# Per-engine orders, per-head exponentials on ScalarE and squares on ScalarE in a two-layer decoder

## The chip, the cores and the metric

One Trainium2 chip, one of its cores. The metric is the device time of one execution in microseconds (us); lower is better.

## What is computed

The input x holds 32 sequences of 128 tokens with 128 channels, the context 32 sequences of 77 tokens. Six sublayers follow one another, each with a residual and a layer norm behind it:

```
x = _layernorm(x + _L0_attn_ref(x, ...))             # causal attention, 16 heads of 8, ALiBi bias
x = _layernorm(x + _L0_xattn_ref(x, ctx, ctx, ...))  # cross attention onto 77 context tokens
x = _layernorm(x + _L0_ffn_ref(x, ...))              # 8 experts with GELU, the best 2 per token
x = _layernorm(x + _L1_attn_ref(x, ...))             # linear attention, elu(.) + 1
x = _layernorm(x + _L1_xattn_ref(ctx, ctx, x, ...))  # 5 sampled context places per head
x = _layernorm(x + _L1_ffn_ref(x, ...))              # spiking layer
```

The two pieces that the change rewrites are the softmax of the cross attention and the hidden layer of the spiking layer:

```
attn = jnp.einsum('bhqd,bhkd->bhqk', q, k) * SCALE
attn = jax.nn.softmax(attn, axis=-1)
...
h = jnp.square(jax.nn.relu(jnp.einsum('bsd,fd->bsf', x, W_fc)))
y = jnp.einsum('bsf,df->bsd', h, W_proj)
```

## The kernel before, in words

The 32 sequences are worked in 8 groups of four (`B = 4`, so 512 tokens). A group passes two halves: half "x" (`first` in every engine's block) is layer 0, half "y" (`second`) is layer 1. `run` (line 218) interleaves the x half of group n with the y half of group n-1. So there is one x half alone at the start (a prologue, 13 to 188 us of the profile), then seven fused periods of some 230 us, then one y half alone (the epilogue, from 1808 us).

The x half has three stages. Stage a1 is causal attention, stage a2 cross attention, each of 22 steps (`NATT`), stage m is the experts in 18 steps. An attention step i works on several chunks at once, a chunk being four heads of one sequence: POOL masks the keys of chunk i+2 (L841), TensorE makes the scores of chunk i ("S", a product into PSUM bank 0 or 1 in turn), VectorE treats the scores of chunk i-1, ScalarE exponentiates chunk i-2 in place in the SBUF buffer `Pq` (L699), TensorE transposes chunk i-4 ("PT", bank 2, L503), ScalarE copies that to SBUF (L688), and TensorE multiplies chunk i-5 by the values ("PV", L459). After each four chunks ScalarE copies PV out in four pieces (L715), VectorE divides by the row sums (L984, L985), TensorE applies the output weights. In a2 VectorE's treatment is two instructions: the maximum of each row and head (L976, 128x308 from PSUM), then scores minus maximum into `Pq` (L977), which also empties the bank:

```
link(g, dve.tensor_reduce(mx[:, k % 4, :], src, AX, ALU.max))
dve.tensor_tensor(Pq[:, k % 4, :, 0:nk], src, bc(mx[:, k % 4, :], nk), ALU.subtract)\
   .then_inc(em(name), 1)
```

TensorE may write the scores of chunk i only when the bank of chunk i-2 is empty. In the y half the sampled attention has 17 "head" steps: DMA spreads rows, VectorE compares them with key numbers (L1268, "hit"), TensorE gathers with 60 small matmuls, VectorE weights the result (L1175, twice), POOL adds pairs (L894); four "score" and "mix" pairs on VectorE with an exponential on ScalarE between them (L773) finish it. Its sample places are four "place" steps on VectorE (`sample_places`). The spiking layer makes h6 (four products, ReLU on ScalarE at L779, squares on VectorE at L1283), then y6 and five spike steps on VectorE.

Each engine takes its instructions in one written order and stops at the first wait. Before the change `schedule` makes a single list, `ORDER`, with the y steps (`after`) and table steps (`beside`) put behind x steps, and all five engines follow that list. `moments` and `normalize` of the two halves share the small tiles `mv`, `vare` and `rs`; with one common list their uses can't overlap.

Of the kernel before, what the change touches and what calls it, by code (L numbers as in the profile page):

```python
# [35 lines left out]
CHAIN = (55, 75)  # L36
# [99 lines left out]
def schedule():  # L136

    after = {  # L140
# [6 lines left out]
        ("a2", 7): [("head", 5)], ("a2", 8): [("head", 6), ("mix", 0)], ("a2", 9): [("head", 7)],  # L147
        ("a2", 11): [("head", 8)], ("a2", 12): [("head", 9), ("score", 1)], ("a2", 13): [("head", 10)],
        ("a2", 14): [("mix", 1)], ("a2", 15): [("head", 11)], ("a2", 16): [("head", 12)],
        ("a2", 18): [("head", 13), ("score", 2)], ("a2", 19): [("mix", 2)], ("a2", 20): [("head", 14)],  # L150
        ("a2", LAST): [("head", 15)],
        "xT2": [("head", 16)], ("m", 0): [("score", 3)], ("m", 1): [("mix", 3)], ("m", 3): ["c5T"],
        ("m", 4): ["y5", "norm5"], ("m", 5): ["norm5b"], ("m", 6): ["xT5"], ("m", 7): ["h6"],
        ("m", 8): ["square", "y6", ("spikes", 0), ("spikes", 1)], ("m", 9): [("spikes", 2)],
        ("m", 10): [("spikes", 3)], ("m", 12): [("spikes", 4)], ("m", 13): ["out"],
    }
    beside = {
        "gates": ["gate_exp", "gate_shares"], ("m", 1): [("tab", 0)], ("m", 6): [("tab", 1)], ("m", 7): [("tab", 2)],
        ("m", 11): [("tab", 3)],
    }  # L160
    steps = ["load", "xT0", "prep1"] + [("a1", i) for i in range(NATT)]
    steps += ["kv2", "xT1", "prep2"] + [("a2", i) for i in range(NATT)]
    steps += ["xT2", "gates"] + [("m", i) for i in range(2 * NE + 2)] + ["end"]
    order = []
    for x in steps:
        order += [("x", x)] + [("x", b) for b in beside.get(x, [])] + [("y", y) for y in after.get(x, [])]
    return order


ORDER = schedule()  # L170


def decoder(nc, a, out):
    NB = a["x"].shape[0]
    G = NB // B
    with ExitStack() as ctx:  # L176
# [25 lines left out]
        def product_read(g, name):  # L202

            return turn(g, name, 2)
# [13 lines left out]
        def run(eng, first, second):  # L218

            def both(gx, gy):  # L220
                for half, step in ORDER:
# [49 lines left out]
        masked = sb("masked", [P, NB])  # L271
# [35 lines left out]
        mv = sb("mv", [P, B, 2])  # L307
        pause = sb("pause", [P, 1])
        vare = sb("vare", [P, B])
        rs = sb("rs", [P, B])  # L310
# [27 lines left out]

        e4, t4, k4 = area(0, [2, T]), area(2 * T, [2, T]), area(4 * T, [B, D])
# [23 lines left out]
        max_ready = signal("row_maxima_ready", NCHUNK)  # L363
        shifted = signal("scores_shifted", NCHUNK)
        probs = signal("probabilities_ready", 2 * NCHUNK)
# [34 lines left out]
        def _(sp):  # L400
# [52 lines left out]
            run(sp, first, second)  # L453
# [3 lines left out]
        def _(pe):  # L457
# [25 lines left out]
            def attention(g, s, i):  # L483
# [198 lines left out]
            run(pe, first, second)  # L682

        @block.scalar
        def _(act):
# [4 lines left out]
            def attention(g, s, i):  # L690
                nk = (P, NKEY)[s - 1]
                if 2 <= i < NCHUNK + 2:

                    k = i - 2
                    if s == 1:
                        act.wait_ge(shifted.sem, shifted.at(g, k + 1))
                    else:
                        act.wait_ge(em(("S", s, k)), product_read(g, ("S", s, k)))
                    act.activation(Pq[:, k % 4, :, 0:nk], Pq[:, k % 4, :, 0:nk], ACT.Exp).then_inc(probs.sem, 1)  # L699
# [52 lines left out]
            def second(g, step):  # L752
# [30 lines left out]
            run(act, first, second)  # L783

        @block.gpsimd
        def _(pool):
# [42 lines left out]
            def inverse_deviation(g, var, done, n):  # L829
# [15 lines left out]
            def first(g, step):  # L845
# [15 lines left out]
                elif step[0] in ("a1", "a2"):  # L861
# [13 lines left out]
                    if i == LAST:  # L875
                        inverse_deviation(g, var_ready, rs_ready, s)
                elif step == "end":
                    inverse_deviation(g, var_ready, rs_ready, 3)

            def second(g, step):  # L880
                if step in ("norm4b", "norm5b", "out"):
                    inverse_deviation(g, var2_ready, rs2_ready, {"norm4b": 1, "norm5b": 2, "out": 3}[step])
# [16 lines left out]
            run(pool, first, second)  # L899

        @block.vector
        def _(dve):
# [38 lines left out]
            def moments(g, src, done, n):  # L941
# [5 lines left out]
                for b in range(B):  # L947
                    m = dve.bn_aggr(mv[:, b, :], stats[:, b, :])  # L948
                m.then_inc(done.sem, 1)

            def normalize(g, src, dst, ready, scaled, n):

                dve.wait_ge(scaled.sem, scaled.at(g, 2 * n))
                for b in range(B):
# [4 lines left out]
            def attention(g, s, i):  # L959
                nk = (P, NKEY)[s - 1]  # L960
                if 1 <= i < NCHUNK + 1:
# [4 lines left out]
                    if k >= 4:  # L966
                        dve.wait_ge(wr(("PT", s, k - 4)), product_done(g, ("PT", s, k - 4)))
# [256 lines left out]
            def second(g, step):  # L1224
# [66 lines left out]
            run(dve, first, second)  # L1291
# [73 lines left out]
```

## Time and profile before

| what | value |
|---|---|
| median of 3 runs | 1969.22 us (1968.28 to 1971.03) |
| the profiled execution | 1952.85 us, its span 1951.0 us |
| busy share of the span | TensorE 81%, VectorE 72%, ScalarE 34%, POOL 33% |
| mean granted TensorE clock | 0.898 |

The span runs from the first to the last instruction; 1.85 us lie around it. "Idle before" is what an engine waited ahead of an instruction, and the name behind the arrow is what ended that wait. PEld is TensorE's weight load. A clock of 1.00 is TensorE's 2.4 GHz level, 0.50 its 1.2 GHz level; a mean between them is a mix of the two.

### The profile page before, as it was taken

Reading aid. Unit: us, or ns where it says so; the run is one execution under the profiler, and the core shown is the slowest. Engines: PE = TensorE matmul, PEld = TensorE weight load, DVE = VectorE, ACT = ScalarE, POOL = GpSimd, SP = SyncE. Lnnn points to the kernel's source line nnn. Section 1 sums busy time; section 2 is a strip of 40 time slices with the busy share of each in tenths; the row PEclk is TensorE's granted clock in tenths of the full one; section 3 lists DMA queues with packets and bytes.
Section 4 is the critical chain, followed back from the end, with each engine's and each line's share of the span. In section 5 each row is a group of like instructions: output and inputs, shape, how many; then the busy total and the mean of one; then the engine's idle time right before and its main releaser. Section 6 shows DMA issues by size and latency. Waiting matters only on the chain. (4 is left out here: it accounts for less than half of the span.)

```text
span 1951.0 us, 38505 instructions
## 1 busy us (share of the span) xinstructions
PE 1589.1 (81%) x15488; PEld 1231.8 (63%) x15488; DVE 1406.8 (72%) x3223; ACT 668.6 (34%) x1367; POOL 641.3 (33%) x914
## 2 busy tenths in 40 slices
PE   6779877997879979798798987899787987879353
PEld 4656667666666657676585666766576765767242
DVE  4534878678786778767786687867878677876585
ACT  4433422434233433334333343243423343333100
POOL 7301633034420544106431164304442063410031
PEclk9889978999789978899898998899878997989756
DMA  6000021000310012000220002100031001200040
GB/s 201 1 1 1 1 79 61 1 15 1 96 44 1 15 34 88 18 1 15 61 78 1 15 1 88 52 1 15 15 90 35 1 15 36 86 18 7 0 138 6
DMA packets 27558, 69.94 MB, mean 36 GB/s; under 512 B 3160, under 2 KB 14456, under 8 KB 27000
## 3 DMA queue, kind: packets, MB, share of 16 engines
q1 hardware_dynamic: 27384, 67.49, 11.3%
q8 instruction: 125, 2.05, 0.4%
q14 instruction: 49, 0.40, 0.1%
HBM read 64.73 MB, written 2.75 MB: 35 GB/s over the span
## 5 line engine op out<-in xcount | busy, mean ns | idle before, releaser
L459 PE MATMUL ps<-KM,qT 128*128 128x308 f32 (+1 forms) x512 | 244.0, 569 | 64.3 <-DVE Pq L977 37.2
L459 PE MATMUL ps<-pt,VM 96*128 96x128 f32 (+1 forms) x2048 | 290.5, 290 | 4.1 <-issue 4.1
L459 PEld LDWEIGHTS ps<-pt,VM 96*128 96x128 f32 (+1 forms) x2048 | 268.2, 205 | 7.6 <-issue 5.5
L894 POOL TENSOR_TENSOR scratch<-scratch 128x160 f32<-128x160 f32 x256 | 144.5, 578 | 383.0 <-DVE scratch L1175 382.2
L831 POOL TENSOR_TENSOR vare<-mv,power 128x4 f32<-128x4 f32 x48 | 9.7, 202 | 775.8 <-DVE mv L948 775.8
L459 PE MATMUL ps<-xT,w_fc 128*128 128x512 f32 x512 | 241.9, 611 | 25.2 <-ACT hT L750 25.2
L459 PEld LDWEIGHTS ps<-w_proj,hT 128*128 128x128 f32 x2048 | 235.9, 192 | 16.3 <-issue 16.3
L699 ACT ACTIVATE Pq<-Pq 128x512 f32<-128x512 f32 (+1 forms) x256 | 140.1, 547 | 304.3 <-POOL Pq L868 159.5
L459 PEld LDWEIGHTS ps<-tab,hit 80*128 80x128 bf16 x7680 | 215.0, 98 | 39.8 <-DVE hit L1268 22.5
L459 PE MATMUL ps<-tab,hit 80*128 80x32 bf16 x7680 | 216.6, 180 | 27.6 <-DVE hit L1268 20.3
L459 PE MATMUL ps<-w_proj,hT 128*128 128x128 f32 x2048 | 237.8, 275 | 0.0
L841 POOL TENSOR_TENSOR KM<-kT,early 128x512 f32<-128x512 f32 (+1 forms) x256 | 227.3, 897 | 16.8 <-PE ps L459 10.6
L750 ACT ACTIVATE hT<-ps 128x512 f32<-128x512 f32 x256 | 151.3, 597 | 233.2 <-PE ps L459 233.0
L503 PEld LDWEIGHTS ps<-early,Pq 128*77 128x77 f32 (+1 forms) x1024 | 128.6, 150 | 138.7 <-ACT Pq L699 70.7
L688 ACT COPY pt<-ps 128x512 f32<-128x512 f32 (+1 forms) x256 | 148.4, 580 | 187.2 <-PE ps L503 185.5
L503 PE MATMUL ps<-early,Pq 128*77 128x128 f32 (+1 forms) x1024 | 165.2, 286 | 53.9 <-ACT pt L688 39.3
L868 POOL TENSOR_TENSOR Pq<-Pq,mx 128x512 f32<-128x512 f32 x128 | 139.4, 1089 | 116.9 <-DVE mx L973 116.8
L459 PEld LDWEIGHTS ps<-xT,w_fc 128*128 128x128 f32 x512 | 86.9, 194 | 141.4 <-ACT hT L750 100.9
L459 PEld LDWEIGHTS ps<-KM,qT 128*128 128x128 f32 x512 | 86.7, 206 | 107.2 <-issue 65.3
L1175 DVE TENSOR_TENSOR scratch<-ps,w 128x320 f32<-128x320 f32 x256 | 117.1, 482 | 44.9 <-PE ps L459 44.6
L1078 DVE SCALAR_TENSOR_TENSOR xb<-ps,gw,xb 128x128 f32<-128x128 f32 x224 | 63.0, 344 | 95.0 <-PE ps L459 94.8
L1268 DVE TENSOR_SCALAR hit<-hit,keys 80x2560 bf16<-80x2560 bf16 x128 | 121.5, 949 | 9.0 <-DMA hit<-u_rows 8.9
(158 smaller groups left out, 2156.4 us busy)
## 6 DMA issues: line engine op xcount, KB each, us to landing
hit<-u_rows SPq DMA_DIRECT2D x128, 400.0 KB, 3.5
xin<-in_x_dram SPq DMA_DIRECT2D x8, 256.0 KB, 3.0
w_fc<-in_L_ffn_fc_w_dram SPq DMA_DIRECT2D x1, 2048.0 KB, 17.6
out_dram<-xs SPq DMA_DIRECT2D x16, 128.0 KB, 1.8
late<-in_late_dram SPq DMA_DIRECT2D x1, 1453.0 KB, 11.1
ctxin<-in_ctx_dram SPq DMA_DIRECT2D x8, 154.0 KB
hT<-in_mask_BxS_if_dram SPq DMA_DIRECT2D x1, 1232.0 KB, 13.0
bias<-in_c_bias_dram SPq DMA_DIRECT2D x1, 1024.0 KB, 8.0
```

The costliest lines, as they stand in the source:

```text
L459: return pe.matmul(o, lhsT, rhs, start=start, stop=stop)
L503: m = pe.transpose(ap(("PT", s, k))[0:nk, n * P:(n + 1) * P], Pq[:, k % 4, n, 0:nk], ident[:, :])
L688: act.copy(dst, ap(name) if src is None else src).then_inc(em(name), 1)
L699: act.activation(Pq[:, k % 4, :, 0:nk], Pq[:, k % 4, :, 0:nk], ACT.Exp).then_inc(probs.sem, 1)
L750: act.activation(hT[:, e % 2, c, :], ap(name), ACT.Gelu).then_inc(em(name), 1)
L831: pool.tensor_tensor(vare[:, :], mv[:, :, 1], power[:, 1, :], ALU.add).then_inc(done.sem, 1)
L841: pool.tensor_tensor(KM[:, i % 4, :, 0:nk], spread_rows(kT[:, b * nk:(b + 1) * nk], HC), headmask[:, c * HC:(c + 1) * HC].unsqueeze(2).bro ...
L868: pool.tensor_tensor(Pq[:, k % 4, :, :], Pq[:, k % 4, :, :], mx[:, k % 4, :].unsqueeze(2).broadcast_to([P, HC, P]), ALU.subtract)\
L894: pool.tensor_tensor(kvs[:, h % HH, 2 * p:2 * p + 2, :, :].rearrange("q b n e -> q (b n) e"), gwt[:, k % 4, :, :, 0, :].rearrange("q b n e ...
L1078: m = dve.scalar_tensor_tensor(out=ys[:, b, :], in0=ap(name)[:, b * P:(b + 1) * P], scalar=gw[:, b, e:e + 1], in1=(ys if e else xs)[:, b, ...
L1175: dve.tensor_tensor(gwt[:, k % 4, :, :, :, :].rearrange("q t n s e -> q t (n s) e"), src, bc(w, 2 * E), ALU.mult).then_inc(em(name), 1)
L1268: dve.tensor_scalar(rows, rows, keyrow[0:NR, 0:1], None, ALU.is_equal)\
```

## The change

Four edits go together. (1) Each engine gets an order of its own: `order_of(engine)` reads a table `BEHIND[engine]` that says behind which x step each y step stands; `run` takes the engine's name. (2) In a2 VectorE makes only the negated maximum; ScalarE makes the exponentials straight from PSUM, one instruction of 77 columns per head with the negated maximum as bias, and it is now ScalarE that empties the score bank. (3) The four squares move from VectorE to ScalarE, behind the four ReLUs. (4) `mv`, `vare`, `rs` exist once per half, and `masked` moves into scratch.

```diff
-ORDER = schedule()
+def order_of(engine):
+    steps, beside = schedule()
+    after = BEHIND[engine]
+    order = []
+    for x in steps:
+        for own in [x] + beside.get(x, []):
+            order.append(("x", own))
+            order += [("x" if step[0] == "tab" else "y", step) for step in after.get(own, [])]
+    return order
+BEHIND = {
...
+    "pe": {
+        "prep1": ["xT3"], ("a1", 1): ["kv4"], ("a1", 2): ["kvsum"], ("a1", 4): ["nd"], ("a1", 9): ["y4"],
+        ("a1", 12): ["xT4"], ("a1", 13): ["q5", "off"], ("a1", 21): ["uT", ("head", 0)], ("a2", 1): [("head", 1)],
+        ("a2", 2): [("head", 2)], ("a2", 4): [("head", 3)], ("a2", 5): [("head", 4)], ("a2", 6): [("head", 5)],
+        ("a2", 7): [("head", 6)], ("a2", 8): [("head", 7), ("head", 8)], ("a2", 9): [("head", 9)], ("a2", 11): [
+           ("head", 10)], ("a2", 12): [("head", 11)], ("a2", 13): [("head", 12)], ("a2", 16): [("head", 13)],
+        ("a2", 20): [("head", 14)], ("a2", 21): [("head", 15)], "gate_exp": [("head", 16)], ("m", 1): [("tab", 0)],
+        ("m", 5): ["c5T", ("tab", 1), "y5"], ("m", 7): ["xT5"], ("m", 8): ["h6"], ("m", 10): [("tab", 2), "y6"],
+        ("m", 12): [("tab", 3)],
+    },
+    "act": {
+        "prep1": ["xT3", "kv4"], ("a1", 12): ["xT4", "q5"], ("a1", 20): ["uT"], ("a2", 8): [("mix", 0)],
+        ("a2", 13): [("mix", 1)], ("a2", 21): [("mix", 2)], ("m", 3): [("mix", 3)], ("m", 5): ["c5T"], ("m", 7): [
+           "xT5"], ("m", 8): ["h6", "square"],
+    },
...
+    "dve": {
+        "load": ["xT3"], ("a1", 2): ["elu"], ("a1", 3): ["kvmask"], ("a1", 5): [("ratio", 0)], ("a1", 8): [
+           ("ratio", 1)], ("a1", 10): ["norm4"], ("a1", 11): ["norm4b"], ("a1", 14): ["scale5", ("place", 0)],
+        ("a1", 16): [("place", 1)], ("a1", 19): [("place", 2), ("place", 3)], "prep2": [("head", 0)], ("a2", 2): [
+           ("head", 1)], ("a2", 3): [("head", 2)], ("a2", 4): [("head", 3)], ("a2", 5): [("head", 4)], ("a2", 6): [
+           ("head", 5)], ("a2", 7): [("score", 0)], ("a2", 8): [("head", 6), ("head", 7), ("head", 8)], ("a2", 10): [
+           ("mix", 0)], ("a2", 11): [("head", 9), ("score", 1)], ("a2", 12): [("head", 10)], ("a2", 13): [
+           ("head", 11)], ("a2", 14): [("head", 12)], ("a2", 15): [("mix", 1)], ("a2", 17): [("score", 2)],
+        ("a2", 19): [("head", 13), ("head", 14)], "xT2": [("head", 15)], "gate_exp": [("mix", 2)], ("m", 1): [
+           ("head", 16)], ("m", 2): [("score", 3), ("mix", 3)], ("m", 3): [("tab", 0)], ("m", 4): ["norm5"],
+        ("m", 6): ["norm5b", ("tab", 1)], ("m", 9): [("tab", 2), ("spikes", 0)], ("m", 10): [("spikes", 1)],
+        ("m", 11): [("spikes", 2), ("spikes", 3), ("spikes", 4)], ("m", 14): ["out", ("tab", 3)],
+    },
...
-                    pe.wait_ge(probs.sem, probs.at(g, (s - 1) * NCHUNK + k + 1))
+                    if s == 1:
+                        pe.wait_ge(probs.sem, probs.at(g, k + 1))
+                    else:
+                        pe.wait_ge(em(("S", s, k)), product_read(g, ("S", s, k)))
...
-                        act.wait_ge(em(("S", s, k)), product_read(g, ("S", s, k)))
-                    act.activation(Pq[:, k % 4, :, 0:nk], Pq[:, k % 4, :, 0:nk], ACT.Exp).then_inc(probs.sem, 1)
+                        name = ("S", s, k)
+                        if k >= 4:
+                            act.wait_ge(wr(("PT", s, k - 4)), product_done(g, ("PT", s, k - 4)))
+                        act.wait_ge(max_ready.sem, max_ready.at(g, NCHUNK + k + 1))
+                        for n in range(HC):
+                            m = act.activation(Pq[:, k % 4, n, 0:nk], ap(name)[:, n * nk:(n + 1) * nk], ACT.Exp,
+                                               bias=mx[:, k % 4, n:n + 1])
+                        m.then_inc(em(name), 1)
...
+                elif step == "square":
+                    for c in range(NF):
+                        act.wait_ge(em(("h6", c)), product_read(g, ("h6", c)))
+                        act.activation(h6[:, c, :], h6[:, c, :], ACT.Square).then_inc(h6_ready.sem, 1)
...
-                        link(g, dve.tensor_reduce(mx[:, k % 4, :], src, AX, ALU.max))
-                        dve.tensor_tensor(Pq[:, k % 4, :, 0:nk], src, bc(mx[:, k % 4, :], nk), ALU.subtract)\
-                           .then_inc(em(name), 1)
+                        dve.tensor_reduce(mx[:, k % 4, :], src, AX, ALU.max, negate=True)\
+                           .then_inc(max_ready.sem, 1)
...
-                elif step == "square":
-                    for c in range(NF):
-                        dve.wait_ge(em(("h6", c)), product_read(g, ("h6", c)))
-                        dve.tensor_tensor(h6[:, c, :], h6[:, c, :], h6[:, c, :], ALU.mult).then_inc(h6_ready.sem, 1)
```

In SyncE's and POOL's tables the y steps keep their own succession too. SyncE's x steps are only the loads and it has "out" behind them as before, so its queue is the same list of DMAs. POOL's head steps stand later against its masking of keys (head 1 to 3 behind step 5 of a2, where head 1 stood behind step 1). Some moves that the text behind speaks of: on VectorE "place" 2 and 3 go from steps 16 and 18 of a1 to 19, "mix" 2 goes from step 19 of a2 to behind the gates, and "head" 14 from step 20 to step 19; on ScalarE "mix" 3 goes from step 1 of m to step 3; on TensorE "xT3" (the transposes at the y half's start) goes from step 1 of a1 to before step 0, and the gather of "head" 16 from before the gate product to behind it.

## Rows read from the trace of the kernel before

**Rows 1.** the page: span and busy time of each engine
```profile
span 1951.0 us, 38505 instructions
...
PE 1589.1 (81%) x15488; PEld 1231.8 (63%) x15488; DVE 1406.8 (72%) x3223; ACT 668.6 (34%) x1367; POOL 641.3 (33%) x914
```
**Rows 2.** per stretch: length, busy of PE, PEld, DVE, ACT, POOL, clock, DMA
```profile
73.20:125.00 51.80, 41.33 (x248) 32.84 (x248) 24.67 (x65) 21.89 (x53) 10.80 (x18) 0.84 0.00 1
...
885.30:962.00 76.70, 59.36 (x334) 43.17 (x333) 62.11 (x121) 33.40 (x71) 47.35 (x58) 0.92 0.08 23
962.00:1040.00 78.00, 65.73 (x1208) 58.99 (x1208) 66.20 (x148) 22.93 (x56) 29.20 (x51) 0.88 0.21 65
1040.00:1113.90 73.90, 69.76 (x397) 49.47 (x396) 47.57 (x136) 27.39 (x44) 2.43 (x4) 1.00 0.04 10
...
1808.00:1951.00 143.00, 60.16 (x1088) 49.00 (x1088) 91.03 (x208) 11.29 (x23) 29.65 (x42) 0.59 0.17 49
```
**Rows 3.** TensorE's waits, 962 to 1040 us: total, times, longest
```profile
PE ps L459 <- DVE Pq L977: 4.8, 4, 1.8
PE ps L464 <- DVE xs L955: 3.1, 1, 3.1
PE ps L459 <- DVE oT L985: 2.8, 1, 2.8
```
**Rows 4.** groups by shape: busy us, mean ns | idle before
```profile
L750 ACT ACTIVATE hT<-ps 128x512 f32<-128x512 f32 x256 | 151.3, 597 | 233.2 <-PE ps L459 233.0
...
L977 DVE TENSOR_TENSOR Pq<-ps,mx 128x308 f32<-128x308 f32 x128 | 61.4, 480 | 4.4
...
L699 ACT ACTIVATE Pq<-Pq 128x308 f32<-128x308 f32 x128 | 59.3, 464 | 144.6 <-DVE Pq L977 144.4
...
L1283 DVE TENSOR_TENSOR scratch<-scratch 128x512 f32<-128x512 f32 x32 | 20.2, 687 | 6.5 <-ACT scratch L779 6.3
...
L726 ACT ACTIVATE kT<-ps,early 128x512 f32<-128x512 f32 x8 | 5.5, 688 | 11.9 <-PE ps L459 11.9
```
**Rows 5.** timeline of TensorE, fused cross attention: start, us, engine, line
```profile
979.26 0.68 PE L459 MATMUL ps<-KM,qT 128*128 128x308 f32 x2
...
982.61 0.77 PE L459 MATMUL ps<-KM,qT 128*128 128x308 f32 x2
```
**Rows 6.** timeline of ScalarE in the fused causal attention
```profile
895.97 0.65 ACT L764 ACTIVATE scratch<-ps 128x512 f32<-128x512 f32 x1
...
896.46 0.65 ACT L765 ACTIVATE scratch<-ps 128x512 f32<-128x512 f32 x1
...
913.46 1.08 ACT L715 COPY pv<-ps 64x128 f32<-64x128 f32 x4
```
**Rows 7.** timeline of the first group's cross attention
```profile
86.57 0.68 PE L459 MATMUL ps<-KM,qT 128*128 128x308 f32 x2
...
87.09 0.60 PE L503 MATMUL ps<-early,Pq 128*77 128x128 f32 x4
...
87.72 0.58 ACT L688 COPY pt<-ps 77x512 f32<-77x512 f32 x1 [0.90 <-PE ps L503]
...
88.42 0.69 PE L459 MATMUL ps<-KM,qT 128*128 128x308 f32 x2
```
**Rows 8.** timeline, end of the fused causal attention
```profile
944.16 1.09 PE L503 MATMUL ps<-early,Pq 128*128 128x128 f32 x4 [3.42 <-ACT pt L688]
...
952.07 0.95 DVE L984 RECIPROCAL rden<-pv 128x128 f32<-128x128 f32 x1 [2.11 <-ACT pv L715]
```
**Rows 9.** timeline, start of the fused expert stage
```profile
1042.26 1.98 PE L459 MATMUL ps<-xT,w_fc 128*128 128x512 f32 x4 [1.66 <-ACT hT L750]
...
1044.90 1.28 ACT L773 ACT_TABLE_LOAD   x1
...
1048.42 1.98 PE L459 MATMUL ps<-xT,w_fc 128*128 128x512 f32 x4 [1.60 <-ACT hT L750]
```
**Rows 10.** timeline of the last group's spiking layer
```profile
1929.58 3.84 PE L459 MATMUL ps<-late,scratch 128*128 128x128 f32 x32 [1.42 <-DVE scratch L1283]
```

More of the change, by code:

```diff
@@ L136, in schedule @@
 def schedule():
-    after = {
[6 rows of a table removed]
[L147 to L156, printed above, removed]
     beside = {
-        "gates": ["gate_exp", "gate_shares"], ("m", 1): [("tab", 0)], ("m", 6): [("tab", 1)], ("m", 7): [("tab", 2)],
-        ("m", 11): [("tab", 3)],
+        "gates": ["gate_exp", "gate_shares"],
     }
@@ L163, in schedule @@
     steps += ["xT2", "gates"] + [("m", i) for i in range(2 * NE + 2)] + ["end"]
+    return steps, beside
+def order_of(engine):
+    steps, beside = schedule()
+    after = BEHIND[engine]
     order = []
     for x in steps:
-        order += [("x", x)] + [("x", b) for b in beside.get(x, [])] + [("y", y) for y in after.get(x, [])]
-    return order
-ORDER = schedule()
+        for own in [x] + beside.get(x, []):
+            order.append(("x", own))
+            order += [("x" if step[0] == "tab" else "y", step) for step in after.get(own, [])]
+    return order
@@ new lines @@
+BEHIND = {
+    "sp": {
+        "load": ["xT3"], ("a1", 6): ["uT"], ("a1", 11): [("head", 0)], ("a2", 3): [("head", 1), ("head", 2)],
+        ("a2", 9): [("head", 3)], ("a2", 10): [("head", 4)], ("a2", 14): [("head", 5), ("head", 6), ("head", 7)],
+        ("a2", 15): [("head", 8)], ("a2", 18): [("head", 9)], ("a2", 19): [("head", 10)], "gate_shares": [
+           ("head", 11)], ("m", 13): [("head", 12), ("head", 13), ("head", 14), ("head", 15), "out"],
+    },
[5 rows of a table added]
+           ("head", 10)], ("a2", 12): [("head", 11)], ("a2", 13): [("head", 12)], ("a2", 16): [("head", 13)],
[8 more added lines that the diff above has]
+    },
+    "pool": {
+        ("a1", 1): ["xT3"], ("a1", 10): ["norm4b"], ("a1", 11): ["xT4"], ("a2", 5): [("head", 1), ("head", 2),
+           ("head", 3)], ("a2", 6): [("head", 4), ("head", 5)], ("a2", 9): [("head", 6), ("head", 7)], ("a2", 12): [
+           ("head", 8)], ("a2", 13): [("head", 9), ("head", 10)], ("a2", 14): [("head", 11)], ("a2", 15): [
+           ("head", 12)], ("a2", 19): [("head", 13)], ("a2", 21): [("head", 14)], "xT2": [("head", 15)], ("m", 3): [
+           ("head", 16)], ("m", 6): ["norm5b"], ("m", 16): ["out"],
+    },
+    "dve": {
[4 rows of a table added]
+           ("head", 5)], ("a2", 7): [("score", 0)], ("a2", 8): [("head", 6), ("head", 7), ("head", 8)], ("a2", 10): [
[5 more added lines that the diff above has]
+        ("m", 11): [("spikes", 2), ("spikes", 3), ("spikes", 4)], ("m", 14): ["out", ("tab", 3)],
+    },
+}
@@ L216, in ap, with run @@
             return ps[:, banks.bank(name), :]
-        def run(eng, first, second):
+        def run(eng, name, first, second):
+            order = order_of(name)
             def both(gx, gy):
-                for half, step in ORDER:
+                for half, step in order:
                     if half == "x" and gx is not None:
@@ L306, in decoder @@
         stats = sb("stats", [P, B, 6])
-        mv = sb("mv", [P, B, 2])
+        mv_of = {half: sb(f"mv_{half}", [P, B, 2]) for half in "xy"}
         pause = sb("pause", [P, 1])
-        vare = sb("vare", [P, B])
-        rs = sb("rs", [P, B])
+        vare_of = {half: sb(f"vare_{half}", [P, B]) for half in "xy"}
+        rs_of = {half: sb(f"rs_{half}", [P, B]) for half in "xy"}
         power = sb("power", [P, 2, B])
@@ L451, in second @@
                         sp.dma_start(group(out, g, P, b, B // 2), xs2[:, b:b + B // 2, :]).then_inc(stored.sem, 16)
-            run(sp, first, second)
+            run(sp, "sp", first, second)
             sp.wait_ge(stored.sem, stored.at((0, G - 1), 32))
@@ L681, in _ @@
             pe.wait_ge(w_loaded, 16 * NLOAD[0])
-            run(pe, first, second)
+            run(pe, "pe", first, second)
         @block.scalar
@@ L779, in second @@
                         act.activation(h6[:, c, :], ap(("h6", c)), ACT.Relu).then_inc(em(("h6", c)), 1)
+                elif step == "square":
+                    for c in range(NF):
+                        act.wait_ge(em(("h6", c)), product_read(g, ("h6", c)))
+                        act.activation(h6[:, c, :], h6[:, c, :], ACT.Square).then_inc(h6_ready.sem, 1)
             act.wait_ge(w_loaded, 16 * NLOAD[0])
             act.wait_ge(prepared, 3)
-            run(act, first, second)
+            run(act, "act", first, second)
         @block.gpsimd
@@ L827, in values, with inverse_deviation @@
                 m.then_inc(vm_ready.sem, 1)
-            def inverse_deviation(g, var, done, n):
+            def inverse_deviation(g, half, var, done, n):
+                mv, vare, rs = mv_of[half], vare_of[half], rs_of[half]
                 pool.wait_ge(var.sem, var.at(g, n))
@@ L897, in second @@
                                            ALU.add).then_inc(kvs_ready.sem, 1)
-            run(pool, first, second)
+            run(pool, "pool", first, second)
         @block.vector
@@ L1289, in second @@
                     assert links["y"] == CHAIN[1], links
-            run(dve, first, second)
+            run(dve, "dve", first, second)
 def constants():
```

23 lines of the change are left out of this document (14 added, 9 removed), and 6 rows, old and new, of the table after.

## The prediction

> **What bounds the kernel now.** I read the page first, for the engines' shares: TensorE is busy 81% of the span, VectorE 72%, ScalarE 34% [rows 1]. No engine is full, so the second view is the busy time by stretch [rows 2]. Of its rows the second to fourth are one fused period of 228.6 us, in the stages a1, a2 and m; the first is the same a2 without a y half beside it, the last is the epilogue. The reader is to see three different limits. In m TensorE works 69.8 of 73.9 us at a clock of 1.00: that stage is TensorE's, and VectorE's 47.6 us lie beneath it. In a2 TensorE has 65.7 and VectorE 66.2 of 78.0 us; neither is full, they wait for each other. In a1 they have 59.4 and 62.1 of 76.7 us. In a1 and a2 the clock is 0.92 and 0.88, so part of TensorE's busy time is work at 1.2 GHz behind its idle stretches. The third view, TensorE's waits inside the fused a2 [rows 3], names what can be had there: 4.8 us in four waits for VectorE's subtraction, 2.8 us for the last division, 3.1 us for the layer norm.
>
> **The sum goes against the profiled execution,** 1952.85 us; the median is 1969.22, that is 16.4 more, and I add those at the end. 0.2% (about 4 us) is what a measurement of this kernel can tell from no change.
>
> **Subtraction away, exponentials per head.** Per group VectorE loses 16 subtractions of 480 ns = 7.7 us; ScalarE loses 16 exponentials of 464 ns = 7.4 us and gains 64 of 77 columns [rows 4]. The price of one of these no row shows. From 512 columns (597 ns) to 128 (1.08 us for four, 0.26 alone) a column costs some 0.88 ns [rows 4, 6], which makes 216 ns for 77; a bias pointer adds 91 (688 against 597): 307 ns alone. Four of them last 4 x 0.307 = 1.23 us if nothing overlaps. Two independent ScalarE instructions start 0.49 us apart though each takes 0.65 [rows 6]; less 435 columns that is 0.11 us apart, so the low end is 3 x 0.11 + 0.31 = 0.64 us. Nearest are the four short copies: 1.08, less 51 columns each (0.18), plus up to four bias pointers (0.36), between 0.90 and 1.26. I take 1.05 us per chunk, 16.8 us per group for 7.4.
>
> Rows show the overlap only for other shapes. The Trainium skill, ScalarE: Activation LUTs, section What ACT_TABLE_LOAD costs, has an ACTIVATE with a bias pointer at 280 ns + 0.833 ns per column, 93 ns of which overlap back to back; for four of 77 columns that estimates 1.10 us, and the sum below would stay within 1 us per period.
>
> ScalarE has room (22.9 of 78.0 us busy); what counts is the chain. The score bank is now emptied by ScalarE, and ScalarE does this behind its copy of the last transposes. So there is a loop: transposes to copy 0.63 us, copy 0.58, exponentials 1.05, scores to transposes 0.52 [rows 7], handoffs 0.1: 2.9 us per step (2.5 to 3.1). Without a gather TensorE's step is 1.85 us from one score product to the next [rows 7], with one 3.35 us [rows 5]. In the fused a2 most steps have a gather and hide the loop. It shows where TensorE's new table has none or where ScalarE's four PV copies (1.08 us) come between: behind steps 4, 10, 12 and 14, 0.2 + 3 x 0.7 to 0.8 = 2.5 us. The term: -4.8 + 2.5 = **-2.3 us** per fused period.
>
> In the prologue's a2 there is no gather at all. Fourteen steps go from 1.85 to 2.9 us: +14.7, and as TensorE then idles a third of each step I add 3 us of lower clock: **+17.5 us once** (9 with the quick exponentials, 28 if TensorE falls to 1.2 GHz, where transposes and scores take about twice as long).
>
> **VectorE's list in a2.** "mix" 2 (2.9 us) and the last weights leave the stretch ahead of the layer norm for m, where VectorE has 26 us free, and "head" 14 goes before the division. The last division then starts when the PV copies are done: of the 2.8 us [rows 3] 1.7 go, and 0.5 us of waiting for a hit; the gather moved behind the gate product uncovers ScalarE's copy of xT2, +0.7. **-1.5 us.** The layer norm's 3.1 us stay.
>
> **Stage m.** Today ScalarE loads the exponential's table for "mix" 3 between the first two experts (1.28 us, and the GELU's again), and TensorE waits 1.60 us for the GELU behind it; another 1.66 us come from the gates [rows 9]. Behind step 3 the loads lie beneath an expert's output product: -1.5. The gate product comes one gather (1.66 us) sooner, less the 0.7 above: -1.0. The tables' and spikes' moves cost nothing, TensorE being the cover; if VectorE fell behind by more than its 26 us, bank 3 would be late. Together **-2.5 us.**
>
> **Squares.** VectorE loses 4 x 687 ns per group, ScalarE gains four, by the GELU's row 597 ns each [rows 4]. Fused, they lie beneath TensorE's next expert: 0. In the epilogue the first three squares of today overlap the ReLUs and TensorE waits 1.42 us at the end [rows 10]; behind the ReLUs four in a row take 2.4, so **+1.7 us once**. The Trainium skill, ScalarE: Activation LUTs, section Rules for kernel authors, says multiplications belong on VectorE; for these fp32 tiles our rows say 597 against 687 ns the other way, and the rule would change only this 1.7.
>
> **Stage a1.** The place steps stand ahead of the last chunks today: TensorE waits 3.42 us for the second to last transposes, and VectorE afterwards 2.11 us for the PV copies [rows 8]. VectorE is full between, so what moving "place" 2 and 3 behind all chunks gives is the 2.1 us of its own wait. The other moves (linear attention sooner, its norm later) I bound by 0 and by 4 us, a quarter of the 17.3 us in which TensorE does nothing there (76.7 less 59.4) [rows 2], and take 1.5; "xT3" ahead of the first scores costs up to 1.3 and I take 1.0. **-2.6 us.** The split of `mv`, `vare`, `rs` and the other DMA-free edits: 0, and no DMA queue is passed, since SyncE's own list is unchanged. POOL's later head steps cost nothing while a buffer of four weighted results is free; VectorE would stall at "weight" first.
>
> **Sum:** a period -2.3 - 1.5 - 2.5 - 2.6 = -8.9, seven of them -62.3; +17.5 + 1.7: -43.1. 1952.85 - 43.1 = 1909.8, with the 16.4: **1926 us**.
>
> **Rivals.**
> A, VectorE is what a period waits for all along: then its 7.7 us of subtraction and 2.9 us of moved mix go whole (10.6), with a1's 2.6 us and m's 2.5: -15.7 per period, 1969.2 - 110 + 19.2 = 1878 us. For it: VectorE's 66.2 us in a2 are the larger figure. Against it: TensorE's 65.7 stay, and only 8.1 us of waits name VectorE's subtraction, division and hit.
> B, the orders bring nothing and only the exponentials count: -2.3 per period, 1969.2 - 16.1 + 19.2 = 1972 us, no change. For it: every wait that a move takes away may come back at the next instruction of an engine whose own list is full. Against it: the table load in front of the second expert is plainly gone from that place.
> C, slower: the loop through ScalarE binds in the fused a2 too. The point is 3.35 us, TensorE's step with a gather; it is passed when four exponentials last over 1.5 us or TensorE, once idle, stays at 1.2 GHz and the loop's own products double (0.52 and 0.60 more: 4.0 us). Then 15 steps wait 0.65 to 1.05 us, some 13 us where the forecast has 2.5: a period changes by -8.9 + 10.5 = +1.6 and the prologue by 28, 1969.2 + 11 + 28 + 1.7 = 2010 us. For it: the clock of 0.84 in the prologue's a2, even without the loop [rows 2]. Against it: eleven of the sixteen steps with scores have a gather behind them.
> D, Square is not in the table set of the GELU: two loads of 1.28 us per group, by the same case of "mix" 3 a wait of 1.6 us [rows 9], 7 x 1.6 + 1.3: 1939 us. The Trainium skill, same page, section Table sets: the hidden batching unit, has cheap functions such as relu and copy in every set; the ReLUs of today's trace sit among GELUs without a load, Square has no row.
>
> **Chances.** Forecast 0.45, A 0.19, D 0.12, B 0.11, C 0.13. The range from 1877 to 1973 takes in A, D and B and leaves out C and what lies beyond A. Faster 0.78 (forecast, A, D and a little of B), same 0.08, slower 0.14.
>
> **What would show it.** L977 is gone from a2 and sixteen times four short exponentials stand at a pitch of 0.25 us or so; TensorE's waits in the fused a2 name ScalarE's exponentials, 2 to 3 us in all, at few places; the first group's a2 lasts near 70 us in place of 51.8; the fused m is near 71.5 us and a1 near 74; no table load stands at the squares. It is wrong if the fused a2 does not fall below 76 us, or if the prologue loses over 30 us.

## The result and the profile after

The changed kernel takes 1871.55 us (median of 4 runs, 1871.01 to 1873.56) against 1970.12 us for the kernel before: ratio 0.9502, 95% interval 0.9485 to 0.9518, 5% faster. The forecast was 1926, the range began at 1877; the time lies below it, and the gain is 98.6 us where 43 were forecast. The profiled execution took 1873.56 us. Of the page:

```profile
span 1871.7 us, 38855 instructions
...
PE 1597.7 (85%) x15488; PEld 1239.7 (66%) x15488; DVE 1331.1 (71%) x3063; ACT 743.9 (40%) x1783; POOL 648.4 (35%) x914
```

VectorE's busy time fell from 1406.8 to 1331.1 us, ScalarE's rose from 668.6 to 743.9, TensorE's is about what it was [rows 1]. By stretch (same columns as [rows 2]): the first group's cross attention, then a1, a2 and m of one fused period, then the last stretch. The stages are parted at three of ScalarE's instructions: its copy of the causal keys, of the second queries, and the gates' exponential.

```profile
73.60:142.20 68.60, 48.36 (x247) 38.06 (x248) 17.43 (x49) 29.43 (x101) 10.81 (x18) 0.77 0.00 1
...
1076.70:1150.00 73.30, 61.55 (x334) 45.51 (x332) 61.85 (x121) 33.30 (x71) 46.99 (x58) 0.88 0.07 19
1150.00:1222.60 72.60, 64.44 (x1206) 58.34 (x1206) 55.41 (x122) 30.18 (x105) 29.60 (x48) 0.85 0.25 75
1222.60:1295.30 72.70, 71.82 (x399) 50.26 (x400) 48.90 (x141) 29.67 (x49) 3.44 (x6) 0.99 0.04 10
1728.00:1871.70 143.70, 60.84 (x1088) 50.09 (x1088) 88.70 (x207) 13.30 (x27) 30.12 (x42) 0.60 0.18 49
```

The first row answers to 51.8 us: +16.8. The fused a1 is 73.3 us (77.6 on the mean of six periods before), a2 72.6 (mean 72.1 against 79.6), m 72.7 (73.9). Of a2's fall 1.7 us are a gather that has moved into m. TensorE's waits in that fused a2, against [rows 3]:

```profile
PE ps L500 <- DVE xs L1007: 3.1, 1, 3.1
PE ps L495 <- DVE oT L1038: 1.8, 1, 1.8
PE ps L495 <- ACT Pq L743: 1.2, 3, 0.4
```

The subtraction's 4.8 us are gone, ScalarE's exponentials took their place with 1.2 us; the division went from 2.8 to 1.8, the norm stayed. In a1 of the same period TensorE's longest waits are for the last division, for norms (three waits) and for the copy of the transposes:

```profile
PE ps L495 <- DVE oT L1038: 3.9, 1, 3.9
PE ps L500 <- DVE xs L1007: 3.7, 3, 2.1
PE ps L542 <- ACT pt L727: 2.2, 1, 2.2
```

A TensorE wait of 3.42 us for the second to last transposes [rows 8] is 2.2 us now; all waits for such copies in that a1 were 5.5 us (885.3 to 962 us of the kernel before). The new instructions, by shape, four exponentials as they stand in the first group, and the end of the squares in the epilogue, as in [rows 4, 7, 10]:

```profile
L743 ACT ACTIVATE Pq<-ps,mx 128x77 f32<-128x77 f32 x512 | 123.1, 325 | 27.9 <-DVE mx L1030 27.1
...
L829 ACT ACTIVATE scratch<-scratch 128x512 f32<-128x512 f32 x32 | 17.4, 619 | 0.0
```

```profile
90.89 0.76 PE L495 MATMUL ps<-KM,qT 128*128 128x308 f32 x2 [0.73 <-ACT Pq L743]
...
91.49 0.60 PE L542 MATMUL ps<-early,Pq 128*77 128x128 f32 x4
...
92.12 0.58 ACT L727 COPY pt<-ps 77x512 f32<-77x512 f32 x1 [1.38 <-PE ps L542]
92.61 0.96 ACT L743 ACTIVATE Pq<-ps,mx 128x77 f32<-128x77 f32 x4
...
93.71 0.76 PE L495 MATMUL ps<-KM,qT 128*128 128x308 f32 x2 [0.73 <-ACT Pq L743]
```

```profile
1848.02 2.17 ACT L829 ACTIVATE scratch<-scratch 128x512 f32<-128x512 f32 x4
...
1850.25 3.84 PE L495 MATMUL ps<-late,scratch 128*128 128x128 f32 x32 [2.76 <-ACT scratch L829]
```

Four exponentials last 0.96 us, each 0.325 alone and so 0.21 from start to start, and in the first group a step is 2.82 us (score product to score product, 90.89 to 93.71). No table load stands at the squares. In the epilogue TensorE waits 2.76 us for them, where it waited 1.42.

### The profile page after: what moved, and what is told of

The parts are those of the page before. It is cut to its first block and busy times, and to the rows that moved or that the text cites. A ratio compares the mean times of both kernels' runs of the same rounds, so it can differ in the third digit from the quotient of the medians.

```text
span 1871.7 us, 38855 instructions
## 1 busy us (share of the span) xinstructions
PE 1597.7 (85%) x15488; PEld 1239.7 (66%) x15488; DVE 1331.1 (71%) x3063; ACT 743.9 (40%) x1783; POOL 648.4 (35%) x914
## 3 DMA queue, kind: packets, MB, share of 16 engines
q1 hardware_dynamic: 27384, 67.49, 12.3%
## 5 line engine op out<-in xcount | busy, mean ns | idle before, releaser
L495 PE MATMUL ps<-pt,VM 96*128 96x128 f32 (+1 forms) x2048 | 281.4, 284 | 3.0 <-issue 3.0
L495 PE MATMUL ps<-KM,qT 128*128 128x308 f32 (+1 forms) x512 | 251.7, 587 | 28.9 <-ACT Pq L743 19.0
L892 POOL TENSOR_TENSOR KM<-kT,early 128x512 f32<-128x512 f32 (+1 forms) x256 | 235.6, 929 | 95.3 <-PE ps L495 89.0
L495 PEld LDWEIGHTS ps<-pt,VM 96*128 96x128 f32 (+1 forms) x2048 | 260.0, 199 | 6.7 <-issue 6.5
L945 POOL TENSOR_TENSOR scratch<-scratch 128x160 f32<-128x160 f32 x256 | 150.6, 610 | 246.1 <-DVE scratch L1228 245.2
L542 PE MATMUL ps<-early,Pq 128*77 128x128 f32 (+1 forms) x1024 | 162.4, 283 | 28.4 <-ACT pt L727 17.3
L495 PEld LDWEIGHTS ps<-xT,w_fc 128*128 128x128 f32 x512 | 86.5, 197 | 114.9 <-ACT hT L796 78.9
L882 POOL TENSOR_TENSOR vare_y<-mv_y,power 128x4 f32<-128x4 f32 x24 | 4.8, 202 | 442.9 <-DVE mv_y L999 442.9
L919 POOL TENSOR_TENSOR Pq<-Pq,mx 128x512 f32<-128x512 f32 x128 | 134.6, 1052 | 66.7 <-DVE mx L1027 66.6
L1321 DVE TENSOR_SCALAR hit<-hit,keys 80x2560 bf16<-80x2560 bf16 x128 | 127.3, 995 | 21.3 <-DMA hit<-u_rows 21.0
L743 ACT ACTIVATE Pq<-ps,mx 128x77 f32<-128x77 f32 x512 | 123.1, 325 | 27.9 <-DVE mx L1030 27.1
## 6 DMA issues: line engine op xcount, KB each, us to landing
hT<-in_mask_BxS_if_dram SPq DMA_DIRECT2D x1, 1232.0 KB, 12.8
```

What stands on the lines that cost most here:

```text
L495: return pe.matmul(o, lhsT, rhs, start=start, stop=stop)
L743: m = act.activation(Pq[:, k % 4, n, 0:nk], ap(name)[:, n * nk:(n + 1) * nk], ACT.Exp, bias=mx[:, k % 4, n:n + 1])
L882: pool.tensor_tensor(vare[:, :], mv[:, :, 1], power[:, 1, :], ALU.add).then_inc(done.sem, 1)
L892: pool.tensor_tensor(KM[:, i % 4, :, 0:nk], spread_rows(kT[:, b * nk:(b + 1) * nk], HC), headmask[:, c * HC:(c + 1) * HC].unsqueeze(2).bro ...
L919: pool.tensor_tensor(Pq[:, k % 4, :, :], Pq[:, k % 4, :, :], mx[:, k % 4, :].unsqueeze(2).broadcast_to([P, HC, P]), ALU.subtract)\
L945: pool.tensor_tensor(kvs[:, h % HH, 2 * p:2 * p + 2, :, :].rearrange("q b n e -> q (b n) e"), gwt[:, k % 4, :, :, 0, :].rearrange("q b n e ...
```

## The experiments

Fifteen runs. Each has its own measurement of the kernel before beside it (medians 1963.9 to 1969.5 us), against which the ratio is taken; where the text gives microseconds above or below the changed kernel, they are against its 1871.55, and as the kernel before differs by some 6 us from one measurement to another, differences of that size are not told from nothing. Line numbers in a run's lines are those of its own kernel. "Period" below is one sixth of the stretch from the second group's start to the eighth's. One row of the stretches' view gives it for each kernel: length, then TensorE's busy time; the difference, over six, is TensorE's idle time per period.

| run | median us (ratio to before, 95%) |
|---|---|
| orders_only | 1880.2 (0.9524 to 0.9585) |
| exps_only | 1981.9 (1.0055 to 1.0109) |
| dve_refill | 1884.4 (0.9545 to 0.9613) |
| first_group_old | 1854.9 (0.9408 to 0.9458) |
| old_a1_steps | 1904.9 (0.9670 to 0.9710) |
| old_a2_steps | 1960.0 (0.9938 to 0.9978) |
| old_m_steps | 1926.4 (0.9779 to 0.9831) |
| squares_on_vector | 1869.7 (0.9496 to 0.9544) |
| one_common_order | 1997.3 (1.0133 to 1.0168) |
| places_back | 1901.5 (0.9649 to 0.9682) |
| first_and_last_old | 1853.3 (0.9399 to 0.9431) |
| pe_heads_as_vector | 1933.7 (0.9794 to 0.9837) |
| pool_heads_as_vector | 1876.4 (0.9516 to 0.9548) |
| vector_tables_early | 1930.7 (0.9785 to 0.9814) |
| before_again | 1967.8 (one execution) |

### Which half of the change carries it

**orders_only** has the five new tables with the old arithmetic:

```diff
-                        for n in range(HC):
-                            m = act.activation(Pq[:, k % 4, n, 0:nk], ap(name)[:, n * nk:(n + 1) * nk], ACT.Exp,
-                                               bias=mx[:, k % 4, n:n + 1])
...
+                        act.activation(Pq[:, k % 4, :, 0:nk], Pq[:, k % 4, :, 0:nk], ACT.Exp).then_inc(probs.sem, 1)
...
-                        dve.tensor_reduce(mx[:, k % 4, :], src, AX, ALU.max, negate=True)\
-                           .then_inc(max_ready.sem, 1)
+                        link(g, dve.tensor_reduce(mx[:, k % 4, :], src, AX, ALU.max))
+                        dve.tensor_tensor(Pq[:, k % 4, :, 0:nk], src, bc(mx[:, k % 4, :], nk), ALU.subtract)\
+                           .then_inc(em(name), 1)
```

Expected: 

> The changed kernel's five orders with the arithmetic of before (subtraction and squares on VectorE, exponentials in place). If the orders carry the gain, a fused period falls by 8 us or more from 231 and the time is 1900 to 1915 us. If VectorE's relief carries it (rival A), the orders are worth under 4 us per period: 1940 to 1960 us. Either way the first group's a2 is back at 52 us.

**exps_only** has the exponentials per head and the old common order for every engine; its squares stay on VectorE.

Expected: 

> The common order of before with the exponentials from PSUM per head; squares stay on VectorE. If the orders carry the gain: the first group loses 17 us, seven periods win 2 each, 1965 to 1980 us. If VectorE's 7.7 us per period go whole: 1970 + 17 - 54 = 1933 us.

Measured: 1880.2 and 1981.9 us. The orders alone give 84 to 90 us; the exponentials alone cost what the first group loses (187.7 or 188.4 to 205.1 us at the second group's start) and give nothing back that shows: TensorE is idle as long in a period as before. Six periods of the kernel before, of the changed one, of orders_only and of exps_only, in this order:

```profile
188.40:1575.20 1386.80, 1180.50 (x11617) 920.39 (x11616) 1055.57 (x2413) 502.06 (x1026) 473.86 (x672) 0.92 0.11 33
```

```profile
205.60:1513.90 1308.30, 1183.05 (x11617) 922.61 (x11617) 999.99 (x2293) 558.47 (x1338) 479.61 (x672) 0.91 0.12 35
```

```profile
188.30:1510.90 1322.60, 1195.99 (x11617) 931.56 (x11617) 1057.22 (x2413) 501.01 (x1027) 479.52 (x672) 0.90 0.12 35
```

```profile
205.10:1603.70 1398.60, 1188.47 (x11618) 926.83 (x11617) 1020.68 (x2318) 550.02 (x1314) 492.24 (x672) 0.92 0.11 33
```

TensorE's idle time per period is (1386.8 - 1180.5)/6 = 34.4 us before, 20.9 after, 21.1 with the orders alone and 35.0 with the exponentials alone. So 13.3 of the 13.5 us are the orders'. (The profiled execution of orders_only took 1872.8 us, 7 less than its other three; in this run the idle time is the surer figure and the length of a period the less sure.) In exps_only the wait for the subtraction has only changed its name: TensorE waits 6.0 us for ScalarE's exponentials where it waited 4.8 to 5.5 for VectorE:

```profile
PE ps L714 <- ACT Pq L962: 6.0, 6, 1.6
```

And in orders_only, where VectorE still subtracts, TensorE waits for the subtraction no more. These are its three longest waits in a fused a2 (1140.6 to 1216.2 us), beside [rows 3]:

```profile
PE ps L500 <- DVE xs L994: 3.1, 1, 3.1
PE ps L495 <- DVE hit L1307: 1.8, 2, 1.6
PE ps L495 <- DVE oT L1024: 1.8, 1, 1.8
```

TensorE is idle 8.5 us of that a2, against 12.3 before and 8.2 in the changed kernel. The wait of 4.8 us that names the subtraction was one that the lists made: it goes with the lists, and not with the arithmetic.

On top of the new orders the exponentials are worth something, since first_group_old (below) has them in the fused periods without the prologue's loss: 1880.2 to 1854.9, 3.6 us per period (it has the squares on ScalarE too, which squares_on_vector below shows to be worth nothing there). In its six periods TensorE is no less idle (21.1 and 20.9) but 3.2 us less busy, its work running at a higher granted clock, 0.92 against 0.90:

```profile
187.70:1489.90 1302.20, 1176.71 (x11617) 919.41 (x11616) 1000.41 (x2293) 559.33 (x1339) 480.50 (x672) 0.92 0.12 35
```

Why the clock is higher with the exponentials on ScalarE no run separates.

**dve_refill** tests rival A, whose figure of 1878 came nearest. One reduction nobody waits for goes behind each maximum:

```diff
+                        dve.tensor_reduce(hT[:, 0, 0, k * HC:(k + 1) * HC], bias1[:, 0:HC, 0:nk], AX, ALU.max)
```

Expected: 

> The changed kernel, with one more VectorE reduction per chunk of the cross attention (SBUF to SBUF, some 0.45 us, nobody waits for it), which gives VectorE back about the 7.5 us per group that the change took. If VectorE's own time bounds a fused period: 7 x 7.5 = 52 us more, about 1925 us. If what was won is the wait for the subtraction in the chain and the orders, VectorE's room takes most of it: 1872 to 1890 us.

Measured: 1884.4 us, 13 above the changed kernel, for 7.4 us more of VectorE in each of eight groups:

```profile
L1032 DVE TENSOR_REDUCE hT<-bias 128x4 f32<-128x308 f32 x128 | 59.2, 462 | 0.0
```

Some of it overlaps its neighbours: VectorE's busy time over six periods is 1031.2 us against 1000.0, 5.2 us more in each. A fused period that VectorE's time bounds would lose 36 to 52 us in seven. Rival A falls: it had the number by accident of size, not by its mechanism. orders_only says the same from the other side, with all of VectorE's work left in place and most of the gain there.

### The prologue and the epilogue

**first_group_old** lets VectorE subtract and ScalarE exponentiate in place while the first group runs alone:

```diff
+                        if g is START:
+                            dve.wait_ge(max_ready.sem, max_ready.at(g, NCHUNK + k + 1))
+                            dve.tensor_tensor(Pq[:, k % 4, :, 0:nk], src, bc(mx[:, k % 4, :], nk), ALU.add)\
+                               .then_inc(em(name), 1)
```

Expected: 

> The changed kernel, but in the first group, whose x half runs alone, VectorE subtracts and ScalarE exponentiates in place as before. Both theories: the first a2 falls from 68.7 to about 52 us and nothing else moves, 1871.6 - 17 = 1855 us. If the slow prologue also set back or helped the periods behind it, it is not 17.

Measured: 1854.9 us, 16.7 under the changed kernel; its first a2 is 50.8 us.

**squares_on_vector** puts the squares back on VectorE, behind step 8 of m; ScalarE keeps the ReLUs.

Expected: 

> The changed kernel with the four squares on VectorE, behind step 8 of stage m. The prediction's step: beneath TensorE in the seven fused periods, 1.7 us less in the epilogue, so 1870 us. Rival: VectorE's queue holds the spikes and bank 3 back, +0.5 us or more per period, 1875 us or more.

Measured: 1869.7 us, 1.9 under the changed kernel. That is 0.1%, too small for the intervals to tell from nothing. What the trace shows is the epilogue's wait, back from 2.76 us to the length it had before:

```profile
1846.13 3.84 PE L495 MATMUL ps<-late,scratch 128*128 128x128 f32 x32 [1.41 <-DVE scratch L1332]
```

TensorE's idle time per fused period is 20.9 us with the squares on either engine.

### Which of the new places count

Three runs put one family of steps back to the common order's places, on all engines but SyncE.

**old_a1_steps:** 

> The changed kernel with only the linear-attention and sample-place steps (xT3 to uT) put back to the places of the common order, on all engines but SyncE. Theory 1, gains are local to the stage in which a step is moved: a1 goes back from 73.2 to 77.7 us, 7 x 4.5 = 32 us, about 1904 us, a2 and m stay. Theory 2, a gain is set by the whole chain through the engines: a2 moves by over 2 us too, in either direction.

**old_a2_steps:** 

> The changed kernel with only the head, score and mix steps put back to the common order. Theory 1: a2 goes back by 5 to 6 us, and m by 1.5 for the table loads of the last mix, together 7 x 7 = 49 us, about 1920 us. Theory 2: the sum of the three put-back runs' losses is not the 98 + 17 us that the orders gave but clearly more or less.

**old_m_steps:** 

> The changed kernel with only the steps from c5T on and the tables put back to the common order. Both: m is TensorE's and stays near 72.7 us, 1868 to 1878 us; the epilogue alone may move by 1 or 2 us.

Measured: 1904.9, 1960.0 and 1926.4 us, 33, 88 and 55 more than the changed kernel. The first went by theory 1: a1 is 78.4 to 78.9 us, a2 did not lengthen (70.7). The second is nearly twice what was expected: a2 is 83.2 us on the mean, longer than the 79.6 of the kernel before, with TensorE idle 12.8 us of it, 4.7 more than in the changed kernel; of the other 6.4 us 1.7 are the gather, back in a2, and the rest is work at a lower clock. The three losses sum to 177 us, 60 more than the 98.6 + 17 that the orders gave: theory 2, the places hang together, and a loss counts partly the mismatch between old places and new ones. The third was a miss: m was taken to be TensorE's and rose to 80.8 us. A part of that is mismatch, not loss: the old table has TensorE's c5T behind step 3 (the new one behind step 5), where the last mix of the new tables is not done, and TensorE waits 3.2 us for it; another 2.8 are for ScalarE's squares, which the old table follows at once by y6.

**places_back** splits a1. Only three VectorE steps move:

```diff
-        ("a1", 16): [("place", 1)], ("a1", 19): [("place", 2), ("place", 3)],
+        ("a1", 15): [("place", 1)], ("a1", 16): [("place", 2)], ("a1", 18): [("place", 3)],
```

Expected: 

> The changed kernel with only VectorE's place steps 1 to 3 back behind steps 15, 16 and 18 of a1. The prediction's term: 2.1 us per fused period, 7 x 2.1 = 15 us, 1886 us, the other part of a1's gain lying with the linear attention's steps. Rival: the place steps carry all of a1's 4.5 us, 1903 us.

Measured: 1901.5 us, 30 more than the changed kernel: the rival. In time the place steps carry nearly all of what old_a1_steps lost (33). Its six periods, and TensorE's waits in one of its a1:

```profile
205.50:1534.90 1329.40, 1188.26 (x11617) 928.18 (x11617) 1006.15 (x2294) 559.47 (x1339) 480.73 (x672) 0.91 0.12 34
```

```profile
PE ps L542 <- ACT pt L727: 5.1, 2, 2.7
PE ps L500 <- DVE xs L1007: 3.9, 3, 2.1
PE ps L495 <- DVE oT L1038: 3.1, 2, 2.5
```

Idle per period is 23.5 us, 2.6 more than in the changed kernel, which is close to the predicted 2.1; the period is 3.5 us longer in this profile. The wait for the copied transposes is 5.1 us where the changed kernel has 2.2. By stage it is all a1: 77.4 us on the mean against 73.3, of which 2.6 are idle time and 1.5 are work at a lower clock. From the eighth group's start to the end the run is 6.8 us longer than the changed kernel, 5.0 of them in the last a1 and 1.8 in the last a2. The two runs lose equal time by different ways: with all of a1's steps put back TensorE is idle 6.9 us more per period, but its work takes 3.0 us less, at a clock of 0.94:

```profile
204.60:1536.20 1331.60, 1165.10 (x11617) 907.52 (x11617) 1002.93 (x2293) 559.17 (x1339) 482.69 (x672) 0.94 0.12 34
```

So idle time alone does not give the time of a stage here.

### Separate lists or better places

**one_common_order** gives all engines one list again, at the new places:

```diff
+BEHIND = {engine: ONE for engine in ("sp", "pe", "act", "pool", "dve")}
```

Expected: 

> The changed kernel with one list for all engines again, made of the new places: a step stands where TensorE's table has it, the head steps and what only VectorE does where VectorE's table has them. If the new places are what counts and the separate lists little: under 20 us above the changed kernel, 1872 to 1890 us. If an engine needs a list of its own (TensorE's gathers must stand elsewhere than VectorE's comparisons): the fused a2 gives back 4 us or more, 1900 us or more.

Measured: 1997.3 us, 28 us (1.5%) above the kernel before; 17 us of that are the first group's exponentials, and it is 15 us slower than exps_only, the old list with the same exponentials. a2 is 80.2 and m 82.4 us. TensorE's idle time per period is 34.7 us, as in the kernel before:

```profile
205.10:1614.70 1409.60, 1201.72 (x11618) 932.30 (x11617) 985.57 (x2294) 560.50 (x1339) 493.15 (x672) 0.91 0.11 32
```

The new places, merged into one list in this way, give nothing; another merge was not run. Three runs then took one engine's steps to another engine's places.

**pe_heads_as_vector:** 

> The changed kernel with TensorE's head steps (the gathers) at the places of VectorE's table, all other lists untouched. If TensorE needs its own places because the gathers hide ScalarE's chain between two score products: a2 gives back 4 to 8 us per period, 1900 to 1925 us. If TensorE's list is free: under 1880 us.

**pool_heads_as_vector:** 

> The changed kernel with POOL's head steps (pair sums) at the places of VectorE's table, so that POOL waits for VectorE's products ahead of masking the next keys. If that blocks the keys, and with them TensorE's scores: 4 us or more per period, 1900 us or more. If POOL is far enough ahead: under 1880 us.

**vector_tables_early:** 

> The changed kernel with VectorE's four table steps at the places of TensorE's table, two to three steps earlier in stage m. If they stand in front of the expert's accumulation and hold its bank: m 72.7 to 78 us or more, 1905 us or more. If VectorE's room in m covers them as the prediction had it: under 1880 us.

Measured: 1933.7, 1876.4 and 1930.7 us. POOL's list is nearly free (+5). TensorE's own places for the gathers are worth 62 us. Its six periods, and behind them one of its fused a2, at a granted clock of 0.79, with two of TensorE's waits in it:

```profile
205.80:1556.60 1350.80, 1187.29 (x11618) 921.46 (x11617) 1005.45 (x2293) 559.11 (x1339) 484.33 (x674) 0.92 0.12 34
1174.00:1255.00 81.00, 68.12 (x1147) 59.83 (x1148) 55.73 (x122) 30.34 (x104) 30.52 (x48) 0.79 0.23 67
```

```profile
PE ps L571 <- DVE xs L1078: 4.7, 1, 4.7
PE ps L566 <- ACT Pq L814: 3.4, 5, 0.9
```

The a2 is 78.1 us on the mean, and TensorE idle 13.0 us of it: all that a2 had won in idle time (12.6 to 8.2) is gone. The waits for ScalarE's exponentials rose from 1.2 to 3.4 us and the norm's from 3.1 to 4.7, so that the gathers hide ScalarE's chain is a part of it and not the whole.

VectorE's own places for the tables are worth 59 us. Its six periods, and TensorE's waits in one m:

```profile
203.70:1558.00 1354.30, 1197.21 (x11617) 932.62 (x11616) 997.08 (x2293) 559.37 (x1339) 479.61 (x672) 0.91 0.12 34
```

```profile
PE ps L569 <- DVE xb L1205: 5.6, 4, 4.2
```

The tables stand ahead of the expert's accumulation (`xb`), which empties the bank that the next expert needs; TensorE waits 5.6 us in four waits, one of 4.2, where the changed kernel has 0.9 in one. VectorE is busy 48.9 of the 81 us of that stage; 3.4 us of the stage's 8.4 more are TensorE's own work, at a clock of 0.95 where it had 0.99.

The three runs' losses, 62, 5 and 59 us, sum to 126, and one_common_order, which makes all these moves together and gives ScalarE and SyncE the common list too, loses 125.7. So the separate lists' worth lies in two places, TensorE's gathers and VectorE's tables. By this sum next to nothing is left for ScalarE's and SyncE's lists, which were not tried by themselves.

### The kernel before, once more

**before_again:** 

> The kernel before, once more with a profile: its profiled execution was 17 us under its median. If a fused period is two-valued (228.6 or 232.7 us, by how the low clock falls), this one has more of the long periods and lies nearer 1965 us.

```profile
187.70:1587.70 1400.00, 1191.43 (x11617) 931.04 (x11617) 1055.63 (x2414) 501.46 (x1026) 473.61 (x672) 0.91 0.11 33
```

It took 1967.8 us. TensorE's idle time per period is 34.8 us, against 34.4 in the first profile; its busy time is 198.6 against 196.8. The two profiled executions differ by 2.2 us per period, 15 us in all, and 1.8 of the 2.2 are TensorE's work: what differs is mostly how much of it fell on 1.2 GHz (granted clock 0.91 against 0.92). The prediction was summed against the shorter one.

### The version that beats both

**first_and_last_old** joins first_group_old with VectorE's squares in the last group only (`if g[1] == G - 1`).

Expected: 

> The changed kernel with VectorE's subtraction in the first group's cross attention and VectorE's squares in the last group's spiking layer, where each half runs alone. Both effects add: 1854.9 - 1.9 = 1853 us, below both kernels.

```profile
188.60:1492.40 1303.80, 1178.62 (x11617) 920.52 (x11616) 1000.02 (x2292) 558.49 (x1339) 480.03 (x672) 0.92 0.12 35
```

Measured: 1853.3 us, ratio 0.9415 to before; 1.6 us of difference to first_group_old are not told from noise, the 18 us to the changed kernel are.

## Why the prediction missed

**Right in kind and size.** The price of four exponentials (1.05 taken, 0.96 measured), and that the loop through ScalarE shows where no gather hides it: 2.9 us per step forecast in the first group, 2.82 measured, +17.5 forecast and +16.8 measured. In the fused a2 the loop was forecast at 2.5 us of waits and shows as 1.2. By the Trainium skill, ScalarE: Activation LUTs, section What ACT_TABLE_LOAD costs, the four were estimated at 1.10; the trace has 0.96, and 0.325 for one where the section's 280 + 0.833 x 77 gives 344 ns. The squares: free in the fused periods, 1.7 forecast and 1.3 of wait measured at the end, at 0.619 us each on ScalarE (2.17 for four in a row) where VectorE took 0.687 [rows 4]. Rival D fell: the ReLUs and squares stand among GELUs without a load.

**The step that failed is the worth of the orders.** The prediction had 6.6 us per period from them (1.5 + 2.5 + 2.6); orders_only has 12 to 13 of time, and 13.3 of TensorE's idle time. By stage, in TensorE's idle time of one period of the two first profiles: a1 from 17.3 to 11.7 us (2.6 forecast, 5.6 measured), a2 from 12.3 to 8.2 (1.5 forecast for the orders; orders_only has 8.5, so 3.8), m from 4.1 to 0.9 (2.5, 3.2). By length, on the mean of six periods, and with the moved gather of 1.7 us counted where it was: a1 4.3 us shorter (2.6 forecast), a2 5.9 (3.8 with the exponentials), m 2.9 (2.5).

Two terms were mis-sized, a1's and a2's. In a2 the prediction read the 4.8 us for which TensorE waits for the subtraction [rows 3] as the price of the subtraction, and gave them to the exponentials. They were the lists': orders_only keeps the subtraction and has none of that wait. Of the moves in a2 it summed only those on VectorE's list and had no term for what TensorE's own places for the gathers win; pe_heads_as_vector loses 62 us without them. In a1 the term for the place steps was 2.1 us, argued from VectorE's wait alone. Put back, they cost 30 us, in a1 4.1 us per period: 2.6 of idle time, which is near the term, and 1.5 of work at a lower clock, which had none. TensorE's own wait of 3.42 us, for a chunk that stood behind place steps [rows 8], was to be read too.

**The exponentials' term was set on the wrong mechanism.** -2.3 us per period was taken as the subtraction's wait less the loop's. Under the common order they give none, since the wait moves to ScalarE; under the new lists they give 3.6, by less busy time of TensorE and hardly by shorter waits. That the term had the right sign and is near this is luck.

**A cover named wrongly.** "The tables' and spikes' moves cost nothing, TensorE being the cover" with VectorE's 26 free microseconds. The moves that were made did cost nothing, m's one wait for VectorE being 0.9 us as before, but not for that reason: vector_tables_early shows 8 us per period lost with VectorE as free as ever. What is free over the stage is not free at the place; the rest was given by the order.

**A sum.** The 0.7 us for the uncovered copy are counted twice, in a2's term and again in m's; with them once the forecast is 5 us lower, 1921 us, and misses all the same.

**The base.** 16.4 us between the profiled execution and the median were added to the sum as if fixed. before_again shows the like between two executions, mostly as work at 1.2 GHz in the fused periods, and the 1952.85 us are the shortest of all executions of the kernel before. The changed kernel's profiled execution and median agree within 2.1 us, so some 17 of the 98.6 never entered the sum. They do not explain the miss: between the two profiled executions alone the gain is 79.3 us, where the sum has 43.1. Why the changed kernel repeats itself and the one before doesn't is open.

## What to carry to other kernels

Where five queues share one written order, read each wait for what stands ahead of it on the releasing engine; moving only that step on only that engine can be worth more than taking work away. An engine's free time in a stage covers nothing if the step stands in front of an instruction that empties a buffer. Look separately at the stretches where the pipeline is not yet full: work handed to an engine that is hidden later can bind there, and the old form can be kept for that one group.

## What was not expected of the hardware

Two profiled executions of the same program differed by 15 us. Over six periods TensorE's idle time was nearly the same (34.4 and 34.8 us per period) and its busy time 10.9 us longer in one, the granted clock being 0.92 and 0.91. And fewer idle microseconds did not always raise the clock: old_a1_steps has 27.8 us of idle time per period and a granted clock of 0.909 over the whole run, the changed kernel 20.9 us and 0.892.
